# Attention and experts on one core: a lead of 17 heads instead of 23, row maxima moved by half batches on GpSimd's queue

## What was changed

LEAD goes from 23 to 17, and the leading scores begin at tile 7 of the shared expert's stage, not 4. The maxima are transposed, copied and moved for 8 heads at a time; all but the first such move are issued by GpSimd, one ahead of every 8 row scatters, instead of by SyncE. The semaphores of queries and keys are separate. The slots of the projections and of the output product change.

```diff
--- before.py
+++ after.py
@@ -53,11 +53,12 @@
     WN = GO + 2 * D
 
 
-    LEAD = 23
+    LEAD = 17
     HEADS = B * H
-    LEAD_FROM = 4
-
-    BESIDE = {0: ("q", 1), 2: ("k", 1), 7: ("rk", 0), 11: ("q", 2), 12: ("k", 2), 14: ("mT", 0)}
+    LEAD_FROM = 7
+    HH = H // 2
+
+    BESIDE = {0: ("q", 1), 2: ("k", 1), 7: ("rk", 0), 11: ("q", 2), 12: ("k", 2), 13: ("mT", 0)}
 
 
     xs_d = nc.dram_tensor("slot_rows", [REG + OVT * P, ROW], f32, kind="Internal").ap()
@@ -104,7 +105,7 @@
     posi = sb("posi", [P, TILES * K], i32)
     nov_i = sb("nov_i", [P, 2], i32)
     mx = sb("mx", [P, 2, 2, H], f32)
-    mTs = sb("mTs", [H, SEQ], f32r)
+    mTs = sb("mTs", [HH, SEQ], f32r)
     rden = sb("rden", [P, 2, 2, 4], f32)
     wcol = sb("wcol", [P, 4, 2], f32)
     wtmp = sb("wtmp", [P, 2, K], f32)
@@ -220,7 +221,8 @@
     sgu_full, ssilu_ok, sact_ok = sem("shared_gu_full"), sem("shared_silu_ok"), sem("shared_act_ok")
     sat_hi, sat_ok = sem("shared_actT_hi"), sem("shared_actT_ok")
     stg_q, stg_k = sem("q_staged"), sem("k_staged")
-    qk_in = [sem(f"qk_in{s}") for s in range(3)]
+    q_in, k_in = [sem(f"q_in{s}") for s in range(3)], [sem(f"k_in{s}") for s in range(3)]
+    ones_in, m0_in = sem("ones_rows_in"), sem("first_maxima_in")
     m_in = [sem(f"m_in{s}") for s in range(3)]
     s_full, max_ok, st_full, exp_ok = sem("s_full"), sem("max_ok"), sem("st_full"), sem("prob_ok")
     pv_ok, ot_ok, norm_ok = sem("pv_ok"), sem("ot_ok"), sem("norm_ok")
@@ -248,9 +250,9 @@
     def extra(n):
 
         b, s = divmod(n, H)
-        kind, b = {10: ("q", b + 3), 13: ("k", b + 3), 7: ("onT", b - 1), 9: ("mT", b + 1), 11: ("o", b - 1),
-                   14: ("v", b + 1)}.get(s, (None, 0))
-        return (kind, b) if kind and 0 <= b < B else None
+        kind, b = {1: ("mT", 2 * b + 1), 3: ("v", b + 1), 7: ("onT", b - 1), 9: ("mT", 2 * b + 2),
+                   10: ("o", b - 1), 11: ("q", b + 3), 14: ("k", b + 3)}.get(s, (None, 0))
+        return (kind, b) if kind and 0 <= b < (2 * B if kind == "mT" else B) else None
 
     def nat(n):
 
@@ -263,11 +265,22 @@
         return range(first, min(first + 2, LEAD)) if t >= LEAD_FROM else range(0)
 
     ONES_ROWS = (3 * HD, 64 + 3 * HD)
-    QK_MOVES = 16 * 12
-
-    def qk_moved(b):
-
-        return QK_MOVES * (b // 3 + 1) + (32 if b % 3 == 2 else 0)
+    MOVES = 16 * 6
+
+    def moved(b):
+
+        return MOVES * (b // 3 + 1)
+
+    def maxima_moved(hb):
+
+        return 32 * (hb // 6 * 2 + hb % 2 + (hb // 2 % 3 > 0))
+
+    def maxima_in(eng, hb):
+
+        if hb == 0:
+            eng.wait_ge(m0_in, 32)
+        else:
+            eng.wait_ge(m_in[hb // 2 % 3], maxima_moved(hb))
 
 
     def s_bank(n):
@@ -312,6 +325,14 @@
     out_v = out[0:TOK, :].rearrange("(t p) c -> p t c", p=P)
     SPARE = out.shape[0] - TOK
     assert SPARE == SLOTS
+
+    def maxima_move(eng, hb, landed):
+
+        b, half = divmod(hb, 2)
+        for par in range(2):
+            lo = 64 * par + 3 * HD
+            eng.dma_start(raw32(QS[b % 3][lo:lo + 1, 4 * half:4 * half + 4, :]), raw32(mTs[par:HH:2, :]))\
+               .then_inc(landed, 16)
 
     def load_w(sp, c, i, e):
 
@@ -382,25 +403,17 @@
                 sp.wait_ge(a_full, USE[("sY", TILES - 1)] + 1)
                 for row in ONES_ROWS:
                     sp.dma_start(raw32(KS[2][row:row + 1, :, :]), raw32(KS[0][row:row + 1, :, :]))\
-                      .then_inc(qk_in[2], 16)
+                      .then_inc(ones_in, 16)
             if b >= 3:
                 sp.wait_ge(st_full, H * (b - 2))
-            for dst, parts, ready in ((QS[s], (0, 1, 0), stg_q), (KS[s], (2, 2, 3), stg_k)):
+            for dst, parts, ready, landed in ((QS[s], (0, 1, 0), stg_q, q_in[s]), (KS[s], (2, 2, 3), stg_k, k_in[s])):
                 sp.wait_ge(ready, b + 1)
                 for par in range(2):
                     for r, part in enumerate(parts):
                         lo = 64 * par + HD * r
                         sp.dma_start(raw32(dst[lo:lo + HD, :, :]),
                                      raw32(stg[part][64 * par:64 * par + 64, :, :]))\
-                          .then_inc(qk_in[s], 16)
-
-        def m_move(b):
-
-            sp.wait_ge(m_ok, b + 1)
-            for par in range(2):
-                src = raw32(mTs[par:H:2, :])
-                lo = 64 * par + 3 * HD
-                sp.dma_start(raw32(QS[b % 3][lo:lo + 1, :, :]), src).then_inc(m_in[b % 3], 16)
+                          .then_inc(landed, 16)
 
         sp.wait_ge(const_ok, FILL_OK)
         sp.dma_start(out[TOK:TOK + SPARE, :].rearrange("(j p) c -> p j c", p=P), fill[:, :, 0:D])\
@@ -413,11 +426,10 @@
             fill_part(i)
         for n in range(1, CHAINS):
             zero_sums(n)
-        m_move(0)
+        sp.wait_ge(m_ok, 1)
+        maxima_move(sp, 0, m0_in)
         qk_move(2)
         for b in range(B + 1):
-            if b + 1 < B:
-                m_move(b + 1)
             if b == B - 1:
                 for e in range(4):
                     load_rows(sp, e, 0, e)
@@ -533,11 +545,13 @@
             pool.wait_ge(ov_add, 16 * OVT)
         pool.sem_inc(fill_free, 1)
         pool.wait_ge(fill_in, 16 * FILL_DMAS)
-        for t in range(TILES):
-            for k in range(K):
-                i = t * K + k
+        PER_HALF = 8
+        for hb in range(1, 2 * B):
+            pool.wait_ge(m_ok, hb + 1)
+            maxima_move(pool, hb, m_in[hb // 2 % 3])
+            for i in range(PER_HALF * (hb - 1), min(PER_HALF * hb, TILES * K)):
                 pool.indirect_dma_start(xs_d, bass.IndirectOffsetOnAxis(ap=posi[:, i:i + 1], axis=0),
-                                        XE[:, t, :], None).then_inc(scat_in, 16)
+                                        XE[:, i // K, :], None).then_inc(scat_in, 16)
 
 
         pool.sem_inc(y_free, 1)
@@ -641,7 +655,10 @@
             k, lo = h // 2, 64 * (h % 2)
             if h == 0:
 
-                pe.wait_ge(qk_in[b % 3], qk_moved(b))
+                pe.wait_ge(q_in[b % 3], moved(b))
+                pe.wait_ge(k_in[b % 3], moved(b))
+                if b == 2:
+                    pe.wait_ge(ones_in, 32)
             if n == LEAD:
                 pe.wait_ge(sact_ok, TILES)
             if n >= 2:
@@ -657,8 +674,8 @@
 
             b, h = divmod(n, H)
             k, lo = h // 2, 64 * (h % 2)
-            if h == 0:
-                pe.wait_ge(m_in[b % 3], 32 * (b // 3 + 1))
+            if h % HH == 0:
+                maxima_in(pe, n // HH)
             if n == 0:
                 pe.wait_ge(sact_ok, TILES)
             if n >= 2:
@@ -694,11 +711,12 @@
                                     identity=ident[:, :])
             last.then_inc(a_full, 1)
 
-        def neg_max_t(b):
-            pe.wait_ge(max_ok, H * (b + 1))
-            bk = claim(("mT", b))
+        def neg_max_t(hb):
+            pe.wait_ge(max_ok, HH * (hb + 1))
+            bk = claim(("mT", hb))
+            b, h = hb // 2, hb % 2 * HH
             for j in range(2):
-                last = pe.transpose(bk[0:H, j * P:(j + 1) * P], in_=mx[:, b % 2, j, :],
+                last = pe.transpose(bk[0:HH, j * P:(j + 1) * P], in_=mx[:, b % 2, j, h:h + HH],
                                     identity=ident[:, :])
             last.then_inc(a_full, 1)
 
@@ -1027,7 +1045,7 @@
             u = (which, b)
             s = 0 if which == "q" else 2
             if b >= 1:
-                sc.wait_ge(qk_in[(b - 1) % 3], qk_moved(b - 1))
+                sc.wait_ge((q_in if which == "q" else k_in)[(b - 1) % 3], moved(b - 1))
             sc.wait_ge(a_full, USE[u] + 1)
             for k in range(2):
                 last = nc.scalar.activation(stg[s][:, k, :], bank_of(u)[:, k * SEQ:(k + 1) * SEQ],
@@ -1457,18 +1475,18 @@
             b, h = divmod(n, H)
             ve.wait_ge(s_full, n + 1)
             if h == 0 and b >= 2:
-                ve.wait_ge(m_ok, b - 1)
+                ve.wait_ge(m_ok, 2 * b - 2)
             nc.vector.tensor_reduce(mx[:, b % 2, :, h], s_bank(n)[:, :]
                                     .rearrange("p (j n) -> p j n", j=2), AX.X, ALU.max, negate=True)\
               .then_inc(max_ok, 1)
 
-        def neg_max(b):
-            u = ("mT", b)
+        def neg_max(hb):
+            u = ("mT", hb)
             ve.wait_ge(a_full, USE[u] + 1)
-            if b >= 1:
-                ve.wait_ge(m_in[(b - 1) % 3], 32 * ((b - 1) // 3 + 1))
-            nc.vector.tensor_copy(mTs[:, :], bank_of(u)[0:H, 0:SEQ]).then_inc(m_ok, 1)
-            ve.wait_ge(m_ok, b + 1)
+            if hb >= 1:
+                maxima_in(ve, hb - 1)
+            nc.vector.tensor_copy(mTs[:, :], bank_of(u)[0:HH, 0:SEQ]).then_inc(m_ok, 1)
+            ve.wait_ge(m_ok, hb + 1)
             ve.sem_inc(a_free, 1)
 
         shared_mul(0)
```

## The program it belongs to

```
xn  = layernorm(x)                               # x: 8 batches x 256 x 256, f32
qkv = xn @ w_qkv.T + b_qkv                       # 16 heads of 16
probs = softmax(q @ k.T / sqrt(16))
att = (probs @ v) @ w_o.T + b_o
# experts: 64, top 6 of softmax(xn @ gate.T), weights renormalised
act = silu(xn @ Wg[e].T) * (xn @ Wu[e].T) * weight
routed = sum over chosen e of act @ Wd[e].T      # 256 -> 2x176 -> 256
shared = silu(xn @ Sg.T) * (xn @ Su.T) @ Sd.T    # 256 -> 2x352 -> 256
out = x + att + routed + shared
```

## The kernel as it stood

| | |
|---|---|
| time, median of 3 runs | 662.07 us (659.61 to 664.86) |
| the profiled execution | 665.28 us, span 663.6 us |
| busy: PE / DVE / ACT / POOL | 83% / 69% / 56% / 53% |
| the chain that ended last | PE 45%, DMA 16%, DVE 13%, issue 9%, SyncE's queue 8% |
| span of 182.5 to 212.2 us (29.7 us) | PE 22.59, DVE 16.09, ACT 12.61, POOL 22.45 us busy, granted clock 0.84 |
| span of 400 to 640 us (experts) | PE 233.39 of 240 us busy, granted clock 0.99, DMA share 1.00 |

### Profiler output for the unedited kernel

One profiled execution on the slowest core, in us unless ns is written; L12 is line 12 of the kernel. 1 busy time (PEld: TensorE's weight loads), 2 busy tenths in 40 slices (PEclk: granted clock), 3 DMA queues, 4 the chain that ended last, 5 costly groups with the idle time before them and its releaser, 6 DMA issues.

```text
span 663.6 us, 13203 instructions
## 1 busy us (share of the span) xinstructions
PE 552.7 (83%) x4026; PEld 475.4 (72%) x4026; DVE 457.3 (69%) x1115; ACT 371.9 (56%) x772; POOL 352.0 (53%) x295
## 2 busy tenths in 40 slices
PE   1868989787596978678997999999999999999940
PEld 0567878664363745445666999899999999999840
DVE  5875988753555647365535888898888888889720
ACT  2542212142433536253674888788888888888630
POOL 1473434477777771000001677677767777776760
PEclk9977979966887979697997999999999999999875
DMA  8989990074838465275203899999999999999756
GB/s 273 320 182 314 227 357 30 9 173 148 204 133 205 149 185 112 28 110 149 84 18 116 188 250 246 241 252 252 250 245 247 253 238 255 246 247 255 154 65 127
DMA packets 89859, 125.08 MB, mean 188 GB/s; under 512 B 9666, under 2 KB 66018, under 8 KB 89560
## 3 DMA queue, kind: packets, MB, share of 16 engines
q1 hardware_dynamic: 66504, 92.29, 50.1%
q0 software_dynamic: 23312, 32.26, 26.5%
HBM read 59.08 MB, written 54.79 MB: 172 GB/s over the span
## 4 chain that ended last, share of the span: by engine, by line
PE 45%; DMA 16%; DVE 13%; issue 9%; SPq 8%; ACT 4%; POOL 2%; DVEq 0%; POOLq 0%; ACTq 0%
PE bank L593 11%; PE bank L595 9%; PE bank L594 9%; SPq L393 7%; DMA KS<-klo 6%; DMA out<-y,ids 5%; DMA sums<-y,ids 4%; PE bank L683 3%; PE bank L667 3%; PE bank L863 2%; PE bank L842 2%; PE bank L651 2%; DVE mx L1461 2%; POOL out L556 1%; DMA base<-x 1%
## 5 line engine op out<-in xcount | busy, mean ns | idle before, releaser
L556 POOL DMA_INDIRECT out<-y,ids x64 | 102.5, 1601 | 151.7 <-ACT y L1131 123.0
L1461 DVE TENSOR_REDUCE mx<-bank 128x2 f32<-128x512 f32 x128 | 84.8, 689 | 75.7 <-PE bank L651 70.1
L556 POOL DMA_INDIRECT sums<-y,ids x64 | 102.2, 1597 | 37.8 <-issue 21.8
L539 POOL DMA_INDIRECT slot_rows<-XE,posi x96 | 92.4, 962 | 34.5 <-issue 34.5
L1076 ACT ACTIVATE EX<-bank 128x512 f32<-128x512 f32 x128 | 73.5, 597 | 51.2 <-PE bank L667 50.0
L593 PE MATMUL bank<-GH,xTH 128*128 128x352 f32 x256 | 94.3, 368 | 1.0 <-DVE xTL L1219 1.0
L651 PE MATMUL bank<-KS,QS 48*128 48x256 f32 x256 | 64.4, 352 | 36.5 <-DMA KS<-klo 35.3
L595 PE MATMUL bank<-GH,xTL 128*128 128x352 f32 x256 | 83.3, 326 | 0.0
L594 PE MATMUL bank<-GL,xTH 128*128 128x352 f32 x256 | 82.9, 324 | 0.0
L593 PE MATMUL bank<-DH,aTH 88*128 88x256 f32 x256 | 74.9, 292 | 8.4 <-DVE aTL L1219 8.3
L595 PE MATMUL bank<-DH,aTL 88*128 88x256 f32 x256 | 73.3, 286 | 0.0
(11 more groups left out here) (152 smaller groups left out, 1406.1 us busy)
## 6 DMA issues: line engine op xcount, KB each, us to landing
raw<-wgu SPq DMA_DIRECT2D x64, 352.0 KB
slot_rows<-fill SPq DMA_DIRECT2D x64, 272.0 KB, 6.0
xin<-slot_rows SPq DMA_DIRECT2D x64, 272.0 KB
raw<-wd SPq DMA_DIRECT2D x64, 176.0 KB
QS<-qhi SPq DMA_DIRECT2D x32, 128.0 KB
KS<-khi SPq DMA_DIRECT2D x32, 128.0 KB
sums<-fill SPq DMA_DIRECT2D x9, 256.0 KB, 6.1
base<-x SPq DMA_DIRECT2D x4, 512.0 KB, 9.1
```

Of the source, the lines that this page charges most:

```text
L539: pool.indirect_dma_start(xs_d, bass.IndirectOffsetOnAxis(ap=posi[:, i:i + 1], axis=0), XE[:, t, :], None).then_inc(scat_in, 16)
L556: pool.indirect_dma_start(sums[n], bass.IndirectOffsetOnAxis(ap=ids[:, c % 4, j:j + 1], axis=0), y[:, c % 4, j, :], None, compute_op=ALU.a ...
L1461: nc.vector.tensor_reduce(mx[:, b % 2, :, h], s_bank(n)[:, :] .rearrange("p (j n) -> p j n", j=2), AX.X, ALU.max, negate=True)\
```

## Expected

The prediction took the attention slots to be bound by a wait, TensorE's for copies of queries and keys, not by an engine. Its sum was 662 - 35 + 7 = 634 us, 8 times in 10 between 618 and 650.

## Timing with the edit

Change in run time: -3.6%.

The changed kernel takes 638.39 us (median of 4 runs, 635.77 to 640.5) beside 663.47 us for the kernel before: a ratio of 0.964, 95% interval 0.957 to 0.971.

What follows compares the result with a forecast made beforehand.

Steps and rivals of the forecast that it cites:

- the copies of queries and keys would no longer be waited for: Attention slots: with lead 17 these copies are wanted 8.8 us later, more than the 6 us wait, so all six waits go.
- the lead by itself is worth up to 35 us: Attention slots, last six batches: lead 17 removes TensorE's waits for queries and keys, a gain of up to 35 us.
- the 7 us given back to the new path of the maxima: Attention slots: GpSimd sets the pace, 12.4 us per half batch against 11.8 of slots; about 7 us lost, less slack.
- the way to the other side: Maxima copies queue behind scatters in flight; every half batch takes 15.5 us, twelve give back 44, kernel 671 us; slower: 0.05.

## Looking back

### Why the prediction was right, and where its steps were not

**The cause of the gain.** Two parts of the change, each worth 12 to 16 us, make the kernel about 24 us faster: the shorter lead, by which a batch's queries and keys are needed six slots later, and the new slots of the projections, which put work of TensorE into the time in which copies are under way. With the maxima moved by half batches (8 heads) on GpSimd's queue and the separate semaphores, but the old lead and the old slots, the kernel took 666.02 us, a ratio of 1.000 (0.995 to 1.005) to the kernel before; from there the lead alone brought it to 650.07, the slots alone to 651.16, both to 638.39.

**Right: the copies of queries and keys would no longer be waited for.** The prediction had them wanted six slots, 8.8 us, later, more than the 6 us of each wait. TensorE stood 35.3 us for them in the kernel before and, by the same view, not at all after.

**Wrong: that the lead by itself is worth up to 35 us.** With the old slots a lead of 17 left 23.9 us of waits, for maxima in place of copies. The prediction named the moved projections nowhere in its sum. In the new order the product of the values stands in slot 3, between the transpose of the maxima of a batch's heads 8 to 15 (slot 1) and their use (slot 8); with it and the other moved pieces these waits are 15.7 us. It is the only moved piece that lies between the two, but which of the four pieces (values, output product, queries, keys) earns the time was not separated.

**Mis-sized, and for another reason: the 7 us given back to the new path of the maxima.** The prediction let GpSimd's queue set the pace, at 12.4 us for two moves and eight scatters. It was 15.7 us of waits, and GpSimd's pace was not the reason: in the changed kernel GpSimd itself waits 0.7 to 4.5 us for the maxima ahead of each of eleven moves in a row. Its own pace for a half batch is 11.3 us, not 12.4: the issue of two moves costs 1.11 us and not 2.2 to 2.5. Only where the copies of queries and keys of batches 3 to 7 were left out did GpSimd have no pause and set the pace, with 22.6 us for a batch.

**Half right: the way to the other side.** The prediction's way to a slower kernel (671 us) was that moves of maxima queue behind scatters and every half batch waits for its landing. Moves of maxima do land late, 5.3 to 6.8 us, and TensorE does wait for them; but once in a batch and not twice, and not behind scatters. With all scatters left out the late moves still took over 6 us and TensorE waited 20.9 us; with the copies of queries and keys of batches 3 to 7 left out one move still took 5.4 us, beside the copies of batch 2, which stayed, and all others 1.6 to 3.6 us; the waits fell to 7.2 us, and the kernel took 623.02 us. The 4 KB moves, issued by GpSimd, meet 12 copies of 128 KB, issued by SyncE, when they are issued in the first half of a batch's slots (they carry its heads 8 to 15); those issued in the second half, for the next batch's heads 0 to 7, meet none and land in 1.6 to 3.1 us. The Trainium skill, "DMA: Bandwidth & Descriptors", section "Issuing engines are not separate DMA queues", says that transfers started by the scalar, sync or GpSimd engine run on the same 16 DMA engines and interleave; the trace agrees, with a DMA share of 1.09 while a move of GpSimd's is in flight beside SyncE's copies, and 5.3 to 6.8 us to land against 1.6 to 3.1 for the same move without them.

**Left out of the sum: 4.9 us ahead of the slots.** The first slot starts at 132.4 us, not 137.3. With the waits for queries and keys joined again it starts at 136.2, since ScalarE then stands 4.1 us for keys that it does not need; in all six runs with separate semaphores it starts at 129.3 to 132.9. But the kernel with joined waits took 641.15 us, a ratio of 0.963 beside 0.964, so that part's worth in time stays open. The six heads that moved out of this stage are not the reason: with the lead of 23 and all else as changed the slots started at 129.3 us.

**Left out of the sum: the clock.** A wait of TensorE was followed by matmuls at half the clock (0.50, 0.42 us in place of 0.28). Over the slots the mean granted clock was 0.83 before, 0.87 after, and 0.95 with the copies of batches 3 to 7 left out. What this is worth in time was not measured by itself.

So the forecast of 634 us came near 638.4 in part by luck, with a sum in which one gain was too large by what another part had to earn, and one loss too small: 35 us of waits taken away less 15.7 put in their place is 19.6 us, and the 25.1 us of the two spans has 17.4 us in the slots, 4.9 ahead of them and 2.8 behind them. The last was not looked into. A lead of 17 with maxima by whole batches was not tried: with it the last plain score of a batch comes only two slots ahead of the batch's first transposed score, so the half batches, which gain nothing alone, may be what makes the shorter lead possible.

### What to carry to other kernels

When a late buffer is given more slack, look for the next thing that is due in the same stretch: here the wait moved from the copies to the small transfer that flies beside them, and two thirds as much of it would have stayed (23.9 of 35.3 us) had the work not been put into that stretch as well. A small transfer that the critical path waits for should be planned by its landing beside the bulk copies of other queues (5.3 to 6.8 us), not by its landing alone (about 2 us). When a change has several parts, price them in all four combinations of the two strongest: one part undone showed only half of the gain, and the other half lay where the sum had no term.

### What the runs showed of the hardware

- The landing of a 4 KB move within SBUF depends on what other queues move: 1.5 to 3.7 us alone or among scatters of its own queue, 3.9 to 8.2 us beside the 12 copies of 128 KB from SyncE, over all the runs.
- A wait of TensorE of 2.9 us was followed by 5 us at a granted clock of 0.50, with matmuls of 0.42 us in place of 0.28. In the run without the copies of batches 3 to 7, with no such wait in each batch, the granted clock stayed at 1.00 from 195.3 to 217.9 us. There 8.5 us less of waiting (15.7 to 7.2) went with some 15 us less of time; that the clock makes up the difference fits, but was not separated from what else the copies cost.
